# Depthwise convolutions of a focal-modulation layer: from one product per tap to banded matrices over image columns

### Which function is being tuned?

```python
B, H, W, C = (16, 24, 24, 32)
...
y = jnp.einsum('bhwc,cd->bhwd', x, Wf) + bf
q = y[..., :C]
ctx = y[..., C:2 * C]
gates = y[..., 2 * C:]
ctx_all = jnp.zeros_like(ctx)
for l, k in enumerate((k0, k1, k2)):
    ctx = gelu(dwconv_same(ctx, k))
    ctx_all = ctx_all + ctx * gates[..., l:l + 1]
ctx_global = gelu(jnp.mean(ctx, axis=(1, 2), keepdims=True))
ctx_all = ctx_all + ctx_global * gates[..., FOCAL_LEVEL:]
modulator = jnp.einsum('bhwc,cd->bhwd', ctx_all, Wh) + bh
x_out = q * modulator
...
```

### Which lines change?

The context is computed in another layout: image columns on partitions (32 rows for 24 columns, times two images of a pair and two channels of a pair), and the pixels' rows y along the free axis. The normalized input is the stationary operand of these products, so they turn the layout on the way. A convolution is then, for each row offset dy and each pair of channels, one product with a 64x64 matrix (two banded 32x32 blocks, one for each channel), made on the host and loaded in three parts. The padded images, the diagonal matrices, the taps on VectorE, and the products with the identity go. Gates 0 to 2 come out of the same products as the context. After the gates VectorE transposes 32x32 blocks back to channels, and the modulator's products follow; the global mean comes from products with a matrix of ones.

```diff
+COLS = 2 * ROWS
+TB = CP * COLS
+CG = CP + LEVELS
...
+        CT0 = big(CG * COLS)
...
+            for l in range(LEVELS):
+                part = slice(TW_AT[l], (TW_AT + [TW_W])[l + 1])
+                sp.dma_start(TW[:, part], toeplitz_in[:, part]).then_inc(toeplitz_loaded[l], 16)
...
-            for l in range(LEVELS):
-                taps = slice(TAP0[l], TAP0[l] + KS[l] ** 2)
-                nc.gpsimd.tensor_tensor(DIAG.rearrange("p (t c) -> p t c", c=C)[:, taps, :],
...
+            for l in range(LEVELS):
+                for kh in range(2):
+                    if (l, kh) in LINEAR:
+                        linear_out(LINEAR[l, kh], 1 - kh)
+                    act.wait_ge(tap_mm, 2 * l + kh + 1)
+                    for r in range(2):
+                        nc.scalar.activation(half_cols((A1, B2, C3)[l], kh, r), half_banks(kh, r), ACT.Gelu).then_inc(gelu_set, 1)
...
+            def bring_ctx(a, chans):
...
+                nc.vector.tensor_tensor(dst, here, bias, ALU.add).then_inc(ctx_dve, 1)
...
+            def gate(l, kh):
...
+                nc.vector.tensor_tensor(dst[:, half].rearrange("p (n c) -> p n c", c=cols),
+                                        src[:, half].rearrange("p (n c) -> p n c", c=cols),
+                                        g.unsqueeze(1).to_broadcast([128, n, cols]), ALU.mult).then_inc(gated, 1)
+
+            def turn(l, a):
...
+                nc.vector.transpose(turned_row((P0T, P1T, P2T)[l], a), by_row((P0, P1, P2)[l], a)).then_inc(turned_p, 1)
...
-                        for j in range(J):
-                            if k == 0:
-                                nc.vector.tensor_scalar(ACC[:, a, j], window(src, l, t, a, j), tap, None,
-                                                        ALU.mult).then_inc(tap_dve, 1)
-                            else:
-                                dve.wait_ge(tap_dve, done - J + 1)
-                                nc.vector.scalar_tensor_tensor(out=ACC[:, a, j], in0=window(src, l, t, a, j), scalar=tap,
-                                                               in1=ACC[:, a, j], op0=ALU.mult, op1=ALU.add).then_inc(tap_dve, 1)
...
+            def ctx_rows(ys):
+                for y in ys:
+                    for j in range(J):
+                        for c0 in range(2):
...
+                            last = nc.tensor.matmul(here, XNW[:, j * L + y * W:j * L + y * W + 32],
+                                                    fpar("wcg")[:, c0 * CG * GROUPS:(c0 + 1) * CG * GROUPS], start=True, stop=True)
...
+            def conv_block(l, kh, k):
+
+                src = by_pair((CT0[:, 0:TB], A1, B2)[l])
+                for i, dy in enumerate(offsets(l)):
+                    ys = slice(max(0, -dy), H - max(0, dy))
+                    there = slice(ys.start + dy, ys.stop + dy)
+                    for r in range(2):
+                        rows = slice(64 * r, 64 * (r + 1))
+                        for q in range(2):
+                            n = (dy + KS[l] // 2) * KB + k if l == 1 else (dy + KS[l] // 2) * CP + 2 * k + q
+                            at = TW_AT[l] + 64 * n
+                            dst = PS[64 * q:64 * (q + 1), 4 * kh + 2 * r + k % 4 // 2, k % 2 * COLS:(k % 2 + 1) * COLS]
+                            last = nc.tensor.matmul(dst.rearrange("p (m y) -> p m y", y=H)[:, :, ys], TW[rows, at:at + 64],
+                                                    src[rows, 2 * k + q, :, there], start=i == 0, stop=i == KS[l] - 1)
+                return last
...
+            for kh in range(2):
+                pe.wait_ge(gelu_set, 2 * (2 * 2 + kh + 1))
+                per_row = C3[:, kh * TB // 2:(kh + 1) * TB // 2].rearrange("p (i y) -> p i y", y=H)
+                for y in range(H):
+                    last = nc.tensor.matmul(PS[:, 4 * kh, 0:64], fpar("sumx"), per_row[:, :, y], start=y == 0, stop=y == H - 1)
+                last.then_inc(sum_mm, 1)
+
+            def by_j(a, src, w, start, stop):
+                for j in range(J):
+                    for g in range(GROUPS):
+                        last = nc.tensor.matmul(PS[C * g:C * (g + 1), 4 * a + j, 0:HALF], fpar(w)[:, C * j:C * (j + 1)],
+                                                turned_row(src, a)[:, g, :, 0:W], start=start, stop=stop)
+                return last
...
```

More of the change, by code:

```diff
@@ L16 @@
 KS = [3, 5, 7]
[L17 to L20, removed]
+KB = C // GROUPS
+CP = C // 2
+ROWS = GROUPS * H
+COLS = 2 * ROWS
+TB = CP * COLS
+CG = CP + LEVELS
+TW_AT = [0, KS[0] * CP * 64, KS[0] * CP * 64 + KS[1] * KB * 64]
+TW_W = TW_AT[2] + KS[2] * CP * 64
 CHUNK = 12
@@ L103, in build_program @@
         PF = big(FRONT_W)
-        DIAG = big(TAPS * C)
-        CP = [big(J * HP * WP).rearrange("p (j h w) -> p j h w", j=J, h=HP) for _ in range(2)]
-        XNT = big(N)
+        TW = big(TW_W)
+        CT0 = big(CG * COLS)
+        A1, B2, C3 = big(TB), big(TB), big(TB)
+        P0, P1, P2 = CT0[:, 0:TB], A1, B2
+        P0T, P1T = big(TB), big(TB)
+        P2T = P0
         QS = big(N)
[L108 to L111, removed]
+        XO = QS
         WPG = big(128)
-        ACC = big(N).rearrange("p (a j h w) -> p a j h w", a=2, j=J, w=W)
+        GA = big(2 * 2 * COLS)
+        GG, GGT, GMASK, GADD = big(128), big(128), big(GROUPS * J), big(J)
         pos[0] = 0
@@ L237, in build_program @@
         summed_y, turned_y, stored = sem("summed_y"), sem("turned_y"), sem("stored")
[L241 to L267, removed]
+        LINEAR = {(1, 0): ("q", 0), (1, 1): ("global", 0), (2, 0): ("q", 1), (2, 1): ("global", 1)}
+        LINEARS = list(LINEAR.values())
+        def by_pair(t):
+            return t.rearrange("p (n m y) -> p n m y", n=CP, y=H)
+        def by_row(t, a):
+            return t.rearrange("p (i g y) -> p g y i", i=C, g=GROUPS)[:, :, a * H // 2:(a + 1) * H // 2, :]
@@ new lines, in turned_row, with half_banks, half_cols, offsets @@
+        def turned_row(t, a):
+            return t.rearrange("p (g y i) -> p g y i", g=GROUPS, y=H)[:, :, a * H // 2:(a + 1) * H // 2, :]
+        def half_banks(kh, r):
+            return PS[:, 4 * kh + 2 * r:4 * kh + 2 * r + 2, 0:2 * COLS].rearrange("p b (k c) -> p b k c", k=2)
+        def half_cols(t, kh, r):
+            return t.rearrange("p (h b k r c) -> p h r b k c", h=2, b=2, k=2, r=2)[:, kh, r]
+        def offsets(l):
+            r = KS[l] // 2
+            return sorted(range(-r, r + 1), key=abs)
@@ L507, in _ @@
             pool.dma_start(RSEL, rows_in).then_inc(rows_loaded, 16)
[L508 to L517 removed]
+            nc.gpsimd.memset(XNW[:, N:N + 8], 0.0).then_inc(tail_zero, 1)
             for a in range(2):
@@ L570, in linear_out @@
+            def linear_out(u, q):
                 kind, a = u
[L571 to L574, removed]
+                act.wait_ge(lin_mm, LINEARS.index(u) + 1)
+                dst, bias = {"q": (QS, fpar("bq")), "global": (GLOBAL, fpar("bg3"))}[kind]
+                nc.scalar.activation(halves(dst, a), quad(q), ACT.Identity, bias=bias).then_inc(lin_act, 1)
@@ L576, in _ @@
             for l in range(LEVELS):
[L577 to L590, removed]
@@ L739, in _ @@
             dve.wait_ge(front_loaded, 16)
-            dve.wait_ge(pads_zero, 2)
-            dve.wait_ge(ctx_mm, 2)
[L742 to L759, removed]
@@ L761, in _ @@
-            done = 0
-            for l in range(LEVELS):
-                src = CP[l % 2]
-                for a in range(2):
-                    for k, t in enumerate(DVE_TAPS[l, a]):
-                        if k == 0:
-                            if l == 0:
-                                dve.wait_ge(ctx_act, 1)
-                                dve.wait_ge(ctx_dve, 1)
-                            else:
-                                dve.wait_ge(gelu_set, 2 * l - 1 + a)
-                        if l >= 1 and a == 0 and below(l, t):
-                            dve.wait_ge(gelu_set, 2 * l)
-                        tap = fpar("taps")[:, TAP0[l] + t:TAP0[l] + t + 1]
-                        for j in range(J):
-                            if k == 0:
-                                nc.vector.tensor_scalar(ACC[:, a, j], window(src, l, t, a, j), tap, None,
-                                                        ALU.mult).then_inc(tap_dve, 1)
-                            else:
-                                dve.wait_ge(tap_dve, done - J + 1)
-                                nc.vector.scalar_tensor_tensor(out=ACC[:, a, j], in0=window(src, l, t, a, j), scalar=tap,
-                                                               in1=ACC[:, a, j], op0=ALU.mult, op1=ALU.add).then_inc(tap_dve, 1)
-                            done += 1
-                        g = GATE_AFTER.get((l, a), {}).get(k)
-                        if g is not None:
-                            gate(*g)
@@ L787, in _ @@
-            nc.vector.tensor_scalar(WPG, fpar("wp"), fpar("gamma"), None, ALU.mult).then_inc(wpg_set, 1)
-            gate(2, 1)
-            dve.wait_ge(glob_set, 1)
```

(217 more changed lines are left out.)

67 lines of the change are left out of this document (29 added, 38 removed).

### What did one profiled run look like?

The page is one execution under the profiler, slowest core; times in us unless marked ns, Lnnn a source line. Parts: engine busy times, 40 slices in busy tenths (PEclk is TensorE's granted clock), DMA queues, the critical chain, the costliest instruction groups (busy, mean ns, idle before and its releaser), DMA issues. The chain is left out here.

```text
span 851.2 us, 19699 instructions
## 1 busy us (share of the span) xinstructions
PE 680.4 (80%) x8288; PEld 416.7 (49%) x8288; DVE 701.4 (82%) x917; ACT 362.5 (43%) x577; POOL 478.3 (56%) x243
## 2 busy tenths in 40 slices
PE   7887786779977658887888788888878887787496
PEld 3554453346645325555555555555554554454142
DVE  3998889664334089999999999999999999995785
ACT  2230001146642755655565555555655665431000
POOL 5000000000001089999999999999999999990000
PEclk9999998789979959999999999999999999998697
DMA  4000000000000737887778777877897787740001
GB/s 177 5 4 4 4 5 4 2 1 1 1 2 16 181 100 187 204 225 205 198 207 229 196 208 202 224 207 201 204 225 202 201 227 206 197 113 2 1 12 47
DMA packets 35080, 102.95 MB, mean 121 GB/s; under 512 B 6768, under 2 KB 8944, under 8 KB 34992
## 3 DMA queue, kind: packets, MB, share of 16 engines
q1 hardware_dynamic: 34768, 100.84, 45.3%
q0 software_dynamic: 224, 0.85, 0.2%
HBM read 98.13 MB, written 3.54 MB: 119 GB/s over the span
## 5 line engine op out<-in xcount | busy, mean ns | idle before, releaser
L547 POOL TENSOR_TENSOR ring<-ring,big 128x1152 f32<-128x1152 f32 x74 | 193.7, 2630 | 4.0 <-DVE ring L923 4.0
L189 PE MATMUL banks<-ring,main_params 128*128 128x288 f32 x592 | 174.0, 423 | 0.6 <-POOL ring L547 0.6
L701 ACT ACTIVATE big<-big,small 128x576 f32<-128x576 f32 x192 | 142.5, 765 | 30.3 <-DVE ring L923 15.8
L923 DVE TENSOR_TENSOR_SCAN ring<-big,banks 128x576 f32<-128x576 f32 x111 | 146.1, 1339 | 1.5
L911 DVE TENSOR_TENSOR banks<-banks,big 128x576 f32<-128x576 f32 x192 | 141.3, 743 | 2.9 <-POOL big L533 1.6
L523 POOL COPY big<-normed 128x288 f32<-128x288 f32 x8 | 3.0, 430 | 242.2 <-DVE normed L443 242.2
L1234 PE MATMUL banks<-big,selectors 96*128 96x512 bf16 x192 | 72.8, 390 | 70.2 <-DVE ring L923 39.9
L189 PEld LDWEIGHTS banks<-ring,main_params 128*128 128x128 f32 x592 | 105.3, 191 | 36.1 <-issue 4.0
L377 PE MATMUL banks<-big 32*32 32x288 f32 x3712 | 96.7, 429 | 21.5 <-issue 17.5
L547 POOL TENSOR_TENSOR normed<-normed,big 128x1152 f32<-128x1152 f32 x36 | 94.4, 2631 | 0.9 <-DVE normed L923 0.9
L781 DVE SCALAR_TENSOR_TENSOR big<-big 128x288 f32<-128x288 f32 x216 | 93.6, 510 | 0.0
(11 more groups left out here) (179 smaller groups left out, 1016.3 us busy)
## 6 DMA issues: line engine op xcount, KB each, us to landing
big<-bc_rows SPq DMA_DIRECT2D x256, 288.0 KB, 4.3
big<-bc_rows SPq DMA_DIRECT2D x128, 144.0 KB, 4.4
bc_rows<-big SPq DMA_DIRECT2D x16, 144.0 KB, 3.3
residual<-x_in SPq DMA_DIRECT2D x2, 576.0 KB, 6.0
out<-big SPq DMA_DIRECT2D x16, 72.0 KB, 1.8
experts<-experts_in SPq DMA_DIRECT2D x1, 896.0 KB, 9.4
main_params<-main_in SPq DMA_DIRECT2D x1, 639.0 KB, 8.2
big<-front_in POOLq DMA_DIRECT2D x1, 574.5 KB, 5.9
```

What stands on the lines that cost most here:

```text
L189: last = nc.tensor.matmul(PS[rows, 2 * p + a, 0:HALF], lhsT, rhs[:, bass.ds(at + a * HALF, HALF)], start=start, stop=stop, skip_group_chec ...
L547: nc.gpsimd.tensor_tensor(slots, slots, CT[k % 5], ALU.mult).then_inc(weighted, 1)
L701: nc.scalar.activation(out, DT[b % 3], ACT.Exp, scale=ANEG[:, s:s + 1]).then_inc(decay_set, 1)
L923: nc.vector.tensor_tensor_scan(slot, DECAY[m % 3], place, 0.0, ALU.mult, ALU.add).then_inc(scanned, 1)
```

### What were the times without the change?

| | |
|---|---|
| time, median of 3 runs | 858.18 us (853.11 to 858.95) |
| the profiled execution | 853.12 us, span 851.2 us |
| TensorE busy in the span | 680.4 us, 80% |
| VectorE busy | 701.4 us, 82% |
| ScalarE, GpSimd busy | 362.5 us, 478.3 us |
| 30 to 80 us: TensorE, VectorE busy, granted clock | 42.58 us, 48.36 us, 0.97 |
| 80 to 120 us: the same | 31.33 us, 36.25 us, 1.00 |
| 0 to 10 us: moved by DMA | 287 GB/s |
| 30 to 200 us: moved by DMA | 2 to 4 GB/s |

### Did it help?

The kernel now needs 4.5% less time.

| | before | after |
|---|---|---|
| time, median | 855.64 us (848.58 to 858.95, 4 runs) | 815.59 us (813.94 to 820.82, 4 runs) |
| span of the profiled execution | 851.2 us | 812.1 us |
| TensorE busy in the span | 680.4 us | 663.8 us |
| VectorE busy | 701.4 us | 619.6 us |
| end of the first LayerNorm | 20.8 us | 19.2 us |

The ratio is 0.9553, with a 95% interval of 0.9472 to 0.9634: 40 us faster, where 60 were forecast (798 us). Nearly all of it lies in the stage, which got 35.7 us shorter (99.9 instead of the 74 us that the prediction added up). Ahead of it lie 1.5 us in which the change has no part: the granted clock of the first 10 us was 1.00 in this execution and 0.87 in that of before.

The account below looks back on a forecast made before the run. TensorE and VectorE, both nearly full on the taps, were taken to bound the first layer's depthwise stage; its new terms summed to 74 us in place of 136, 62 us less, giving 798 us expected, range 778 to 826.

Parts of the forecast that it names:

- the stage: First layer's depthwise stage, from the end of the first LayerNorm to the product with q: 74 us in place of 136.
- neither engine could be relieved alone: In the old depthwise stage TensorE (95.9 us) and VectorE (93.6 us on taps) are both nearly full.
- turn the image and evict it: Start of the stage: 192 small products at 55 ns, about 10 us, and their eviction, 2 us.
- convolutions and linear products: Middle of the stage: 480 64x64 products at 65 ns, 31 us, and 16 linear products at 331 ns, 5 us.
- sums over the image: Behind the convolutions, for the global context: 48 products at about half of 331 ns, 7 us.
- modulator, last passes, product with q: End of the stage: 96 modulator products, 11 us; last gelu, gate, transposition and product with q, some 8 us.
- The rival of the prediction: Convolutions' 64x64 products don't overlap: 106 us, stage 149 us, time near 872 us; slower by over 1% had chance 0.04.

### Why was the prediction right in its sign and its range, and too low by 18 us?

**The main cause.** The convolutions were shared between two engines that were equally full, and the change relieves both. That is shown: with VectorE's taps left out of the old kernel the stage took 127.6 us, with TensorE's left out 127.5, in place of 135.6; so neither half by itself was worth more than about 8 us. With both replaced by banded products the stage takes 99.9 us, and the kernel 815.6 us for 855.6. The claim that neither engine could be relieved alone, read from two busy times of 96 and 94 us in a stretch of 126, was right.

**Why TensorE does the whole work in less than its old share.** Before, it had 3,682 small records, most of them taps, 26 ns of busy time each, and 17.5 us of gaps that no other engine ends (the profile puts them to "issue"). Its rows between 117 and 131 us in the timeline before are bursts of 128 records:

```profile
116.94 3.04 PE L377 MATMUL banks<-big 32*32 32x288 f32 x128 [0.69 <-issue]
120.67 3.06 PE L377 MATMUL banks<-big 32*32 32x288 f32 x128 [0.69 <-issue]
124.39 3.05 PE L377 MATMUL banks<-big 32*32 32x288 f32 x128 [0.66 <-issue]
```

One starts 3.7 us after the other, 29 ns for each record with its gap, and not because of VectorE: with VectorE's taps left out, 19.2 us of such gaps stayed. So the old stage was near a floor given by the number of records, 3,682 at 29 ns being 107 us, and 4,034 of all kinds 117 of the 126 us; the load of the matrices, below, shows what the gaps are. The banded products have 960 records, of 40 ns each: 38.3 us, and without gaps, since 128 of them last 5.1 us, longer than the 3.7 us from burst to burst. With four of the seven row offsets of the 7x7 convolution left out, 256 of the narrower records, the stretch of the convolutions got 8.5 us shorter and two new waits of 0.5 us showed, so these records were worth 35 ns each: they are the path there. The Trainium skill, "TensorEngine Tiling (Array Packing)", section Tiling Modes, says that four 64x64 tiles work independently, weight loads included. The trace agrees: with 40 ns a record one of four tiles gets one every 160 ns, for 184 columns in the commonest shape, 0.87 ns a column; products on the full array took 276 ns for 288 columns (8.8 us for 32 records), 0.96 ns a column. So the tiles overlap fully.

**Where the sum was too small.** The prediction added up 74 us for the stage from products counted in the source and prices per product from rows of the profile before; it took 99.9. By stretches:

| step, as the prediction put it | forecast | measured |
|---|---|---|
| turn the image and evict it | 12 us | 16.1 us |
| convolutions and linear products | 36 us | 47.3 us |
| sums over the image | 7 us | 18.9 us |
| modulator, last passes, product with q | 19 us | 17.6 us |

The step that failed is the count: products were counted in the source, and prices taken from rows that count records, two for each float32 product. For the linear products that is more than the whole miss (16 times 331 ns forecast, 32 times 276 measured; the row that gave the 331 ns ran at a granted clock of 0.78, these at 1.00). For the convolutions 480 at 65 ns should have been 960; at that price they would have taken 62 us. The price was too high at the same time (40 ns measured), so 31 us became 38.3 and not 62. That the two errors opposed each other is luck: with the right counts at its own prices the whole sum would have come to some 139 us, no less than the old stage. The last row of the table comes out near for the same reason: the modulator's products took 13.9 us for a forecast 11, the rest 3.7 for 8.

The sums over the image, products with a matrix of ones, were the worst: "about half" of a 331 ns product was guessed for 64 columns, and 96 records took 198 ns each. Their weight loads, 128x128 anew for each record although the matrix is the same, were busy 18.8 of the 19.0 us, and even at a granted clock of 1.00 the records came 160 ns apart, where 64 columns at the 0.96 ns of the linear products would be 61 ns. So it is loading that they cost, not columns; this is read from these rows, and no run changes the loads alone. The clock added to it. It was 1.00 under the convolutions and fell to 0.50, the 1.2 GHz level, at 87.7 us, within the sums; from there the records came 213 ns apart, which makes some 3.4 us more for 64 of them. With the sum taken over one row in place of 24 the clock stayed at 1.00 and the stage was 19.0 us shorter, of which 16.7 lie at the sums and 1.2 in the modulator behind them; the kernel took 802.6 us. The sums, 11.9 us above their forecast, are the largest single part of the missing gain.

**The load of the matrices was not free.** The prediction counted nothing for 6.55 MB, because their third part is wanted late. It is; the harm was to something else, the products that turn the image. They run in bursts of 128 records. While DMA moved 384 GB/s (19 to 24 us), TensorE stood idle for 3.50 us behind the first burst. Within that idle time its granted clock fell from 1.00 to 0.50, so that the second burst took 4.28 us for the 2.30 of the first. The bursts came 5.8 and 6.2 us apart. With the second and third part of the matrices held back until the turning was done, they came 3.5 us apart at a clock of 1.00, the turning took 10.9 us in place of 16.1 (12 were forecast), the stage got 3.3 us shorter and the kernel took 810.1 us. The size varies from one execution to another: in the two others that load at once, with sums or with row offsets left out, the longest gap was 4.34 and 3.89 us and the turning took 15.0 and 14.4 us.

A record and its weight load are two instructions, so that a burst is 256 of them. The Trainium skill, "Runtime: NRT & Kernel Launch", section Instruction fetch mechanics, says that an engine's instructions come in blocks of 256 by DMA, at a cost that is mostly hidden. The size agrees with the bursts; "mostly hidden" does not hold here, neither before (0.69 us behind 3.04) nor under the load (3.50 us behind 2.30). The trace shows that the gaps are this loading. The queue of instruction packets (packets, MB, share of 16 engines), before and after:

```profile
q8 instruction: 65, 1.06, 0.5%
q8 instruction: 46, 0.75, 0.4%
```

These are packets of 16 KB. There are 19 fewer after, and TensorE has 2,436 records less (8,288 before, 5,852 after), which with their loads are 4,872 instructions, 256 for each packet. And in the kernel before, in the changed one and in the one that holds the matrices back, each gap put to "issue" in the stage ended 1.2 to 1.6 us after one of these packets had landed. The packet ahead of the 3.50 us gap started at 21.6 us; with the matrices held back it started at 19.3. Why it started later under the load is not shown.

**The rival of the prediction**, 64x64 products that run one after the other for 106 us, did not come about: they took 38.3 us, since the tiles overlap.

### What carries over to other kernels?

Count records, not products of the source, when a price per record is taken from a trace: in float32 each product of this kernel was two, with two weight loads. Where two engines share a stage and are both near full, leaving out one share is worth little (8 us of 136 here); look for a form that has fewer and larger instructions, since at about 29 ns for a small record TensorE's number of instructions was a limit by itself here. A sum by products with a matrix of ones paid a full weight load for each record, 198 ns for 64 columns here, so that the small things behind a big one (19 us of sums behind 47 us of convolutions) want a price of their own.

### What did the runs show of the hardware that was not expected?

- A load of several MB on the same core slows TensorE's small products although none of them waits for its data: a gap of 3.50, 4.34 and 3.89 us in three executions, beside 329 to 422 GB/s, and gaps of 1.1 to 1.3 us beside 7 GB/s.
- TensorE's gaps for "issue" between bursts of 128 records ended 1.2 to 1.6 us after a 16 KB instruction packet had landed, with the small products of the kernel before as with those that turn the image.
- The transposition of 128x1536 float32 on VectorE took 2.87 us, 1.6 times the 1.76 us of an elementwise product of the same size. Six of them (17.1 us) lay in idle time; no run leaves them out, and none shows that they cost anything.
- TensorE's granted clock fell to 0.50 within the sums, products of 64 columns with a full weight load each, while its rows were busy without a gap, in all three executions that have the sums whole; with the sum over one row it stayed at 1.00. The 64x64 products ahead of the sums ran at 1.00.
